# Output-weight setup moved into head 0, absorb products moved into the first probe loop, and the block-scale divide moved behind a row maximum

## What was changed

`W_O` is loaded into `xn` behind the transposes of batch 0, no longer into the ring of `prob`. The products that make `wvo` and the output bias, and ScalarE's copies of them, move from the first probe loop into double steps 0 to 5 of head 0 of batch 0. The absorb products of heads 3 to 7, which stood ahead of the probe loop, are done inside it behind probes 1 and 3; the projected values come behind probe 5 as before, their move on VectorE behind probe 9. The shift rows of head 0 are sent ahead of the key transfers of slot 3, and slot 5 of batch 0 is projected in double step 1 of head 0. In every head that quantizes a tile, `q.divide()` stands behind `reduce_probe(6)`.

```diff
--- before.py
+++ after.py
@@ -119,7 +119,7 @@
 
     FIRST_ORDER = {1: 0, 2: 1, 0: 2}
     FIRST_ALONE = {0: 4, 1: 4, 2: 1}
-    N_SETUP = 8
+    N_SETUP = 10
 
     assert 2 * LAT == P and D == P and DK == P and NT * P == S and H == NT
 
@@ -187,6 +187,7 @@
         rstd = sb("rstd", [P, NT])
         minus_mean = sb("minus_mean", [P, NT])
         xn = sb("xn", [P, NT, D])
+        wo = xn
         xn_t = sb("xn_t", [P, S])
         k_hi2 = sb("k_hi2", [P, S], F32R)
         keys = [sb(f"keys{i}", [P, S], F32R) for i in range(2)]
@@ -207,7 +208,6 @@
         shift_rows = sb("shift_rows", [2 * NT, P], F32R)
         prob = sb("prob", [P, 2 * NRING, HALF])
         wuq, wuk, wuv = (prob[0:rows, 2 * k:2 * k + 2, :].rearrange("p r n -> p (r n)") for k, rows in enumerate((W, DC, W)))
-        wo = prob[:, 6:8, :].rearrange("p r (h n) -> p (r h) n", n=D)
         prob_lo = sb("prob_lo", [P, NRING, NSPLIT * P], F16)
 
         prob_hi = prob[:, :, :].bitcast(BF16).rearrange("p r (n two) -> p r n two", two=2)[:, :, :, 1]
@@ -278,6 +278,7 @@
 
         kk_projected, kk_hi_ready = sem("kk_projected"), sem("kk_hi_ready")
         kk_lo_ready = sem("kk_lo_ready")
+        wo_loaded = sem("wo_loaded")
         first_keys_loaded, first_rows_loaded = sem("first_keys_loaded"), sem("first_rows_loaded")
         kk_loaded = [sem(f"kk_loaded{s}") for s in range(NSLOT)]
         cq_copied = sem("cq_copied")
@@ -305,7 +306,7 @@
         chain_v, chain_q = Chain(sem("chain_v"), 2), Chain(sem("chain_q"), 8)
 
 
-        N_DOWN_W, N_UP_W, N_FFN_W = 10, 10, 5
+        N_DOWN_W, N_UP_W, N_FFN_W = 10, 9, 5
         N_CONSTS = 19
 
         W_TURNED = 3 * DC + 2
@@ -374,6 +375,8 @@
 
             if (h, u) in KK_SLOTS and b + 1 < B:
                 return b + 1, KK_SLOTS[h, u]
+            if b == 0 and h == 0:
+                return (0, 5) if u == 2 else None
             return (b, KK_SLOTS_LATE[h, u]) if (h, u) in KK_SLOTS_LATE else None
 
         def lows(b, s):
@@ -453,7 +456,6 @@
             load(up_w_loaded, wuk[:, :], W_UK)
             load(up_w_loaded, wuv[0:DC, :], W_UV)
             load(up_w_loaded, wuv[DC:DC + 1, :], row(b_UV))
-            load(up_w_loaded, wo[:, :, :], W_O.rearrange("(h p) n -> p h n", p=P))
 
             sp.dma_start(bo_row[:, :], row(b_O)).then_inc(out_stored[0], 16)
             sp.dma_start(bdkv_row[:, :], row(b_DKV)).then_inc(out_stored[1], 16)
@@ -566,6 +568,8 @@
                 sp.dma_start(kk[h][QK - 1:QK, cols(s)].bitcast(F32), lo[at + DC:at + W, :].bitcast(F32)).then_inc(signal, 16)
 
             load_x(1)
+            sp.wait_ge(xn_transposed, 2)
+            sp.dma_start(wo[:, :, :], W_O.rearrange("(h p) n -> p h n", p=P)).then_inc(wo_loaded, 16)
             sp.wait_ge(tiles_cleared, 2 * H)
             load_first(0, 1, first_keys_loaded)
             load_first(0, 2, first_keys_loaded)
@@ -575,9 +579,9 @@
             load_first(0, 0, first_rows_loaded)
             for h in range(1, GROUPS[0][1]):
                 load_first(h, 0, kk_loaded[0])
+            load_shift(0, 0, 0)
             load_kk_high(0, 3)
             load_kk_low(0, 3)
-            load_shift(0, 0, 0)
             copy_cq(0, 0)
             load_kk_high(0, 4)
             load_kk_low(0, 4)
@@ -738,6 +742,20 @@
                 act.wait_ge(whole_used, NT * (n + 1))
                 nc.scalar.copy(ctx_t[:, :], values_ps[1][:, 0:HALF - SPLIT]).then_inc(ctx_moved, 1)
 
+            def copy_wvo(h):
+
+                if h % 4 == 0:
+                    act.wait_ge(setup_pe, 8 + h // 4)
+                at = h * DC % P
+                ins = nc.scalar.activation(wvo[at:at + DC, h * DC // P, :], values_ps[h // 4][0:DC, h % 4 * P:(h % 4 + 1) * P],
+                                           ACT.Copy, scale=unscale[:, 0:1])
+                if h % 4 == 3:
+                    ins.then_inc(setup_act, 1)
+
+            def copy_bias_out():
+                act.wait_ge(setup_pe, N_SETUP)
+                nc.scalar.copy(bias_out[:, :], miscB[:, 0:D]).then_inc(setup_act, 1)
+
             def exponentials(n, u):
                 tile = key_tile(n, u)
                 if tile >= NRING:
@@ -760,6 +778,13 @@
                             above_half(n + ahead, h + ahead, k // 2)
                         if u == 1 and kk_slot(b, h, 0):
                             kk_high(*kk_slot(b, h, 0))
+                        if b == 0 and h == 0 and u in (2, 3):
+                            copy_wvo(2 * u - 4)
+                            copy_wvo(2 * u - 3)
+                        if b == 0 and h == 0 and 5 <= u < 9:
+                            copy_wvo(u - 1)
+                        if b == 0 and h == 0 and u == 10:
+                            copy_bias_out()
                         if u == 3 and in_stage(b, h, 2):
                             copy_xq_t(i - 1, STEADY[2])
                         if u == (3 if h else 5) and in_stage(b, h, 1):
@@ -813,16 +838,6 @@
 
                 nc.scalar.mul(absorb[:, 0, first:past, :], src.rearrange("p (h c) -> p h c", c=W), SCALE).then_inc(setup_act, 1)
 
-            def copy_wvo(g, src):
-
-                act.wait_ge(setup_pe, 6 + g)
-                act.wait_ge(scales_ready, 2)
-                for h in range(4 * g, 4 * g + 4):
-                    at = h * DC % P
-                    ins = nc.scalar.activation(wvo[at:at + DC, h * DC // P, :], src[0:DC, h % 4 * P:(h % 4 + 1) * P],
-                                               ACT.Copy, scale=unscale[:, 0:1])
-                ins.then_inc(setup_act, 1)
-
             act.wait_ge(setup_pe, 1)
             copy_turned(scores_ps[0][:, 0:3 * (W + DC)], 0, 3)
             for half in range(2):
@@ -837,18 +852,17 @@
             copy_turned(values_ps[1][:, 0:2 * (W + DC)], 6, 2, False)
             nc.scalar.copy(head_t[:, :, W + P:], values_ps[1][:, 2 * (W + DC):2 * (W + DC) + H * W].rearrange("p (h c) -> p h c", h=H))\
               .then_inc(setup_act, 1)
-            act.wait_ge(setup_pe, 5)
-            absorb_high(3, H, values_ps[0][:, 0:(H - 3) * W])
             for k in range(0, PLEAD, 2):
                 above_half(k // NSTEP, k // NSTEP, k % NSTEP // 2)
+                if k == 0:
+                    act.wait_ge(setup_pe, 5)
+                    absorb_high(3, 6, values_ps[0][:, 0:3 * W])
                 if k == 2:
-                    copy_wvo(0, scores_ps[1])
+                    act.wait_ge(setup_pe, 6)
+                    absorb_high(6, H, values_ps[1][:, 0:2 * W])
                 if k == 6:
-                    copy_wvo(1, scores_ps[0])
-                if k == 10:
-                    act.wait_ge(setup_pe, 8)
-                    nc.scalar.copy(bias_out[:, :], values_ps[1][:, 0:D])
-                    nc.scalar.copy(bias_c[:, :], values_ps[1][:, D:D + DC]).then_inc(setup_act, 1)
+                    act.wait_ge(setup_pe, 7)
+                    nc.scalar.copy(bias_c[:, :], values_ps[1][:, 0:DC]).then_inc(setup_act, 1)
                 if k == 14:
                     kk_high(0, 3)
                 if k == NSTEP + 2:
@@ -1180,10 +1194,11 @@
                         largest(i, q)
                         q.scales()
                         q.invert()
-                        q.divide()
                     if weights:
                         wquant.exponents()
                     reduce_probe(6)
+                    if s1:
+                        q.divide()
                     if weights:
                         wquant.steps()
                     if not last:
@@ -1259,14 +1274,18 @@
             absorb_low(0, 3, rowmax_ps[0][:, 0:3 * W])
             kk_low(0, 1)
             kk_low(0, 0)
-            dve.wait_ge(setup_act, 5)
-            absorb_low(3, H, values_ps[0][:, 0:(H - 3) * W])
             for k in range(1, PLEAD, 2):
                 probe_max(k // NSTEP, k // NSTEP, k % NSTEP)
+                if k == 1:
+                    dve.wait_ge(setup_act, 5)
+                    absorb_low(3, 6, values_ps[0][:, 0:3 * W])
+                if k == 3:
+                    dve.wait_ge(setup_act, 6)
+                    absorb_low(6, H, values_ps[1][:, 0:2 * W])
+                if k == 9:
+                    dve.wait_ge(setup_act, 7)
+                    split_values(0, 0, values_ps[0])
                 if k == 11:
-                    dve.wait_ge(setup_act, 8)
-                    split_values(0, 0, values_ps[0])
-                if k == 13:
                     split_halves(0, 0)
                 if k == 15:
                     split_maxima(0, 0)
@@ -1535,6 +1554,26 @@
                     else:
                         last = tr(miscB[0:m, t * P:(t + 1) * P], wq_down[:, k:k + m], ident[:, :])
                 last.then_inc(setup_pe, 1)
+
+            def wvo_products(g):
+
+                if g == 0:
+                    pe.wait_ge(c_moved, 1)
+                    pe.wait_ge(wo_loaded, 16)
+                else:
+                    pe.wait_ge(setup_act, 7)
+                for h in range(4 * g, 4 * g + 4):
```

(52 more changed lines are left out.)

## What the kernel has to compute

```python
h = layernorm(x)                                  # x: (8, 1024, 128)
c_q, c_kv = h @ W_DQ + b_DQ, h @ W_DKV + b_DKV    # 32 wide
q = [c_q @ W_UQ + b_UQ, c_q @ W_QR + b_QR]        # 8 heads, 128 + 32
k = [c_kv @ W_UK + b_UK, h @ W_KR + b_KR]
v = c_kv @ W_UV + b_UV
o = softmax(q k^T / sqrt(160)) v
x = x + o @ W_O + b_O
x2 = layernorm(x)
# fp4: blocks of 16, scale = max|block| / 6, values rounded to the FP4 grid
g, u = fp4(x2) @ fp4(w_gate)^T, fp4(x2) @ fp4(w_up)^T      # 352 wide
out = x + fp4(silu(g) * u) @ fp4(w_down)^T
```

## Baseline

| | |
|---|---|
| time before, median of 3 | 1371.44 us (1370.76 to 1373.62) |
| profiled execution | 1374.54 us, span 1372.6 us |
| PE busy | 1282.1 us (93%) |
| VectorE (DVE) busy | 1128.4 us (82%) |
| ScalarE (ACT) busy | 1031.1 us (75%) |
| GpSimd (POOL) busy | 1061.9 us (77%) |
| granted TensorE clock, mean | 0.961 |

### Its profile

One profiled execution on the slowest core, in us unless ns is written; L12 is line 12 of the kernel. 1 busy time (PEld: TensorE's weight loads), 2 busy tenths in 40 slices (PEclk: granted clock), 3 DMA queues, 4 the chain that ended last, 5 costly groups with the idle time before them and its releaser, 6 DMA issues.

```text
span 1372.6 us, 33844 instructions
## 1 busy us (share of the span) xinstructions
PE 1282.1 (93%) x11297; PEld 871.4 (63%) x11297; DVE 1128.4 (82%) x2868; ACT 1031.1 (75%) x2210; POOL 1061.9 (77%) x1676
## 2 busy tenths in 40 slices
PE   5899998999999999999999999999999999999856
PEld 3555565667666676667666676667666676666544
DVE  4376766888988988888988988888988988899677
ACT  3388877887878877888778878887878887877521
POOL 4087777888888888888888888888888888999700
PEclk8589999999999999999999999999999999999977
DMA  3210011102111011101111011101110021100000
GB/s 92 60 45 23 18 45 41 32 24 63 44 32 33 22 52 47 37 25 53 47 39 33 12 57 51 37 25 50 47 35 23 6 63 50 37 10 10 22 5 16
DMA packets 58549, 50.19 MB, mean 37 GB/s; under 512 B 15509, under 2 KB 42966, under 8 KB 58376
## 3 DMA queue, kind: packets, MB, share of 16 engines
q1 hardware_dynamic: 58376, 48.03, 12.5%
HBM read 10.04 MB, written 4.19 MB: 10 GB/s over the span
## 4 chain that ended last, share of the span: by engine, by line
PE 67%; DVE 15%; issue 8%; ACT 6%; POOL 2%; SPq 1%; ACTq 0%; POOLq 0%; DMA 0%; DVEq 0%
PE scores_ps L1451 15%; PE rowmax_ps L1434 13%; PE values_ps L1479 8%; PE values_ps L1465 5%; PE values_ps L1467 5%; DVE pair_max L993 4%; PE miscA L1522 3%; ACT above L687 2%; PE miscA L1508 2%; PE miscB L1511 2%; PE miscB L1498 2%; ACT prob L747 2%; PE values_ps L1485 1%; DVE quant L334 1%; PE miscB L1491 1%
## 5 line engine op out<-in xcount | busy, mean ns | idle before, releaser
L628 POOL TENSOR_TENSOR prob_lo<-prob 128x256 f16<-128x256 f32 x1020 | 637.3, 645 | 214.9 <-ACT above L687 211.4
L747 ACT ACTIVATE prob<-scores_ps 128x512 f32<-128x512 f32 x1024 | 612.4, 601 | 186.1 <-PE scores_ps L1451 180.0
L993 DVE CUSTOM_DVE_ANT_0 pair_max<-rowmax_ps,above 128x512 f32<-128x512 f32 x512 | 351.9, 687 | 159.2 <-ACT above L687 152.4
L1451 PE MATMUL scores_ps<-cq,kk 100*128 100x512 f32 x1024 | 403.9, 462 | 20.3 <-ACT prob L747 14.3
L630 POOL TENSOR_TENSOR prob_lo<-prob 128x256 f16<-128x256 f32 x510 | 362.5, 711 | 4.5 <-ACT prob L747 4.5
L687 ACT ACTIVATE above<-rowmax_ps 128x512 f32<-128x512 f32 x512 | 304.1, 594 | 27.9 <-PE rowmax_ps L1434 22.6
L1451 PEld LDWEIGHTS scores_ps<-cq,kk 100*128 100x128 f32 x1024 | 177.3, 192 | 97.7 <-ACT prob L747 52.5
L1434 PE MATMUL rowmax_ps<-kk,cq 98*128 98x512 f32 x512 | 216.3, 422 | 18.1 <-DVE row_max L993 15.9
L1465 PE MATMUL values_ps<-cval,prob 128*128 128x65 f16 x3072 | 222.6, 194 | 3.6 <-DVE prob_lo L1281 2.2
L1465 PEld LDWEIGHTS values_ps<-cval,prob 128*128 128x128 bf16 x3072 | 207.0, 101 | 28.0 <-issue 12.0
L1467 PE MATMUL values_ps<-cval,prob_lo 128*128 128x65 f16 x3072 | 221.3, 194 | 0.0
(11 more groups left out here) (260 smaller groups left out, 1798.9 us busy)
## 6 DMA issues: line engine op xcount, KB each, us to landing
kk<-stage_hi SPq DMA_DIRECT2D x125, 66.0 KB
kk<-stage_hi SPq DMA_DIRECT2D x125, 64.0 KB
kk<-stage_lo SPq DMA_DIRECT2D x125, 64.0 KB
kk_diff<-stage_hi SPq DMA_DIRECT2D x64, 66.0 KB
x_in<-in_L_attn_h_t_dram SPq DMA_DIRECT2D x8, 512.0 KB, 4.4
out_dram<-y SPq DMA_DIRECT2D x64, 64.0 KB
x_res<-in_L_attn_h_t_dram SPq DMA_DIRECT2D x56, 64.0 KB, 1.9
cq<-cq SPq DMA_DIRECT2D x8, 392.0 KB
```

Of the source, the lines that this page charges most:

```text
L628: pool.tensor_tensor(prob_lo[:, r, part], prob[:, r, part], prob_hi[:, r, part], ALU.subtract)
L747: nc.scalar.activation(prob[:, u % 2 * NRING + tile % NRING, :], scores_ps[u % 2][:, :], ACT.Exp).then_inc(prob_ready, 1)
L993: nc.vector.tensor_tensor_reduce(out=pair_max[:, :], in0=rowmax_ps[1][:, :], in1=above[:, j % 2, :], scale=1.0, scalar=LOWEST, op0=ALU.add ...
L1451: mm(to[:, :], kk[h][:, t * P:(t + 1) * P], cq[par][h % 2][:, cols(half)], start=True, stop=True)\
```

## Expected

The prediction took a serial chain on TensorE to bound the kernel where the change acts first. From 1371.4 us it took 1.5 us for setup and head 0 and 1 us for the divide: about 1369 us, range 1362 to 1374.

## On the chip

New time over old: 1.0144, so slower.

The changed kernel takes 1392.84 us (median, 1389.01 to 1397.43) against 1372.25 us before: 1.0144 of the time before (95% interval 1.0118 to 1.0169), about 20 us slower. The profiled execution took 1390.83 us, its span is 1389.0 us.

The account below looks back on a forecast made before the run.

Parts of the forecast that it names:

- a gain of 1.5 us in setup and first head: Setup and head 0: first score 6 us earlier, much of it given back in head 0, net about -1.5 us.
- 1 us by the later divide: Moved divide: -1 us counted over 24 heads, since only heads where VectorE has a backlog gain.
- the work before the maximum after it stays the same: Typical head, behind the moved divide (0.66 us): the work ahead of the maximum after the next probe's is unchanged.
- The forecast's rival: Bias products cost 7 us, not 4; later divide delays step 7's maximum 0.2 us in 24 heads: 1376 us; slower 0.18.
- the next probe there finds its maximum already done: Typical head, divide (0.66 us) right ahead of the row maximum: the next probe already has its maximum; no size given.
- The first score was expected near 60.5 us: Setup: earlier shift rows take back 3.59 us, absorb products between probes another 2 to 3: a gain of 6 us.
- the 4.5 us expected: Head 0: TensorE is busy 10.38 of 11.40 us at clock 0.50, so moved products lengthen it by an estimated 4.5 us.

## Review

### Why the prediction was wrong

Forecast were 1369 us with a range of 1362 to 1374, from a gain of 1.5 us in setup and first head and of 1 us by the later divide; measured were 1392.84 us against 1372.25 us, 1.44% slower (1.18% to 1.69%).

**The main cause of the loss is the moved divide, and in it the collision with GpSimd.** With the divide alone put back ahead of the row maximum of double step 6 the changed kernel took 1369.52 us, 0.9986 of the time before; with the divide alone moved in the old kernel it took 1394.95 us, 1.0168 of it. Behind that row maximum VectorE's divide runs while GpSimd subtracts, because the same clipped probe releases both, and it takes a mean of 1.07 us where it took 0.69. The two operations behind it were longer beside GpSimd already before the change (0.67 and 0.54 us in the mean, 0.41 and 0.28 with GpSimd's part left out) and did not make up for it (0.61 and 0.51). With GpSimd's subtraction of that step left out the late divide takes 0.65 us, and the kernel (1359.08 us) is 9 us faster than the one with the early divide and the same part left out (1368.12 us).

**The step that failed: "the work before the maximum after it stays the same".** The forecast counted operations and took their durations along to the new place. In the 53 heads that quantize 480 columns while probes run, the seven 480-column operations of the quantizer together went from a mean of 5.48 us to 5.78 us. The kernel with the divide put back has 5.49 us, and the old kernel with the moved divide 5.78 us. The divide filled time in which VectorE would have waited for the clipped probe and in which GpSimd waited for the same probe. Moved, it left 0.60 us idle in heads 1 and 2 of most batches (0.19 us in the mean of all heads) and became longer. In one head read line by line, the row maximum of step 7 came 0.70 us later, after 0.20 us of slack had been used; TensorE, which had waited 15.9 us in all for row maxima, then waited 34.0 us. With the divide put back alone it waited 16.0 us.

**The forecast's rival had the way but not the size.** It named a delay of 0.2 us in each of 24 heads from the later divide, 4.8 us, and 3 us more for the output-bias products in head 0, together 1376 us (by the forecast's own terms nearer to 1378: 1371.4 - 1.5 + 3 + 4.8). The delay is 0.8 us in three of a batch's eight heads, 0.3 to 0.4 us in three, and none in two, and the divide was moved in 56 heads, eight in each of seven batches. The longer divide was not in the rival's sum. The bias products took 3.38 us in head 0, no longer than the 3.65 us before.

**That "the next probe there finds its maximum already done" was true, and it spoke against a gain.** TensorE had no idle time in that stretch before the change (busy 13.15 of 13.15 us from 894.85 us on), and the maximum of step 6 could not come earlier: its clipped probe released GpSimd at 897.62 us, and VectorE began the maximum at 897.64, right behind the divide. VectorE was busy 8.49 of the 9.00 us from 896 us on, so what lengthened its work there could come out at TensorE. Still 1 us of gain was counted, over 24 heads.

**The setup came out as forecast, as far as it can be told.** The first score was expected near 60.5 us and came at 61.48, against 66.66 before; of this lead of 5.2 us, 1.3 us was left at the shift rows of head 1, so head 0 up to there gave back 3.9 us against the 4.5 us expected. That this fits is in part luck: the 4.5 us was an estimate beside a granted clock of 0.50, and the first 11.4 us of head 0 ran at 0.80; what the clock gave was not measured. A net gain of 1.5 us was forecast; with the divide put back the kernel is 1.9 us ahead, by an interval from 4.7 us faster to 0.7 us slower. The time of the setup varies from run to run: in the run with the divide moved alone the first score, by the same setup code, came at 64.62 us, at a mean granted clock of 0.68 between 31 and 60 us, and in the profile before at 66.66 us at 0.62; the changed setup had 0.50 in the same stretch.

**What is shown and what is not.** Leaving GpSimd's work out shows that the late divide costs time only together with it. But the kernels without it have shorter operations behind the divide in both orders, hence more slack, so that the 0.60 us of idle time could still be the cause at the slack of the real kernel. A third run speaks against that. With GpSimd started earlier, the late divide stayed long (1.11 us), the two operations behind it got shorter (0.61 to 0.43 and 0.51 to 0.45 us), and the kernel went from 1392.84 to 1383.86 us: behind the divides of heads 1 and 2, where VectorE still idled 0.60 us, the loss fell from 0.8 us to 0.1, and behind that of head 3, where it idled 0.08 us at most, it stayed at 0.8. How the loss splits between the divide and the two operations behind it is not shown, nor why the late order is faster than the early one without GpSimd's part.

### What to carry to other kernels

Before an operation is moved on VectorE, look at what GpSimd does in the old place and in the new one: a duration that a row shows belongs to its neighbours as much as to the operation. Work that stands ahead of a wait may be there for free; behind the wait it can delay all that follows, and where the wait's event also releases GpSimd, it runs beside it. Where an engine works without a pause up to something the bounding engine waits for, the question is not which of its results comes earlier but whether the whole stretch gets longer.

### What the runs showed of the hardware

VectorE's divide and GpSimd's subtractions held each other up, and of two that overlapped the one that started second got longer. A divide of 480 columns that started 0.62 us behind a pair of GpSimd subtractions, and so during the second of them, took 1.08 us, with the pair ending at 907.56 us and the divide at 908.07 us; one that started 0.03 us ahead of such a pair kept its 0.66 us, and the pair took 1.68 us and not 1.19. Without GpSimd it took 0.65 us. Not every operation of VectorE was hit: the row maximum, which reads one operand from PSUM, took 0.69 us at most in all 512 cases of the changed kernel, also where it started together with such a pair (906.37 us). The Trainium skill, "SBUF — State Buffer", section "SBUF: two separate sides", says that VectorE and GpSimd share one pair of ports as an exclusive lock, that an operation of VectorE with two inputs in SBUF takes it against a GpSimd operation that reads SBUF, and that whichever starts first has it for the whole instruction while the other is blocked. The traces agree by these numbers for the divide, which has two such inputs. The two operations behind it have one input, and were longer beside GpSimd too (0.70 us for the first, 0.41 without it). The blocked time stands in the duration of the operation, not in the idle time ahead of it, so no wait in the profile names it.
